# The list of routed pieces, made for all experts at once in one unit

### Which function is being tuned?

```python
xn = _layernorm(x)
# recurrence: one scan over the 1024 positions of each of 8 sequences
hidden, forget_gate, input_gate = jnp.split(xn @ W1 + b1, 3, axis=-1)
diff = softplus(-forget_gate) - softplus(-input_gate)
log_coeffs, log_values = -softplus(diff), -softplus(-diff) + log_g(hidden)
a_star = cumsum(log_coeffs)
out_h = exp(a_star + cumlogsumexp(log_values - a_star))
s = out_h @ W2 + b2
# experts
topk_ids = jnp.argmax(logits, axis=-1)            # logits = xn @ gate_w, E = 32
tokens_per_expert = jnp.zeros((E,), jnp.int32).at[topk_ids].add(1)
order = jnp.argsort(topk_ids)
g = _grouped_mm(xs[order], routed_gate_w, tokens_per_expert)
u = _grouped_mm(xs[order], routed_up_w, tokens_per_expert)
d = _grouped_mm(jax.nn.silu(g) * u, routed_down_w, tokens_per_expert)
return x + s * silu(shared_out + d[inv])
```

### What was edited?

The list isn't built expert by expert along a row any more. `numbers` now holds the piece numbers down the partitions (p and p + 32), and for each half of 32 pieces one operation compares the first pieces of all experts with them, another marks the expert whose last piece it is; one sum over the experts gives, per partition, the expert and how much smaller the piece is; a transpose of 32 x 32 blocks turns these four columns into rows, and two casts write `listed`. All of it is issued in unit 8. `after_lists` stays at unit 15. GpSimd clears `by_piece` once before the recurrence.

```diff
@@ -878,6 +878,7 @@
 
 
     KD, NB, D, B, NCH = z.KD, z.NB, z.D, z.B, z.NCH
+    assert z.E == UNIT
     CPS = z.S // CHUNK
     assert CPS == 2 and B >= 2
     UPS = CPS * NB
@@ -899,12 +900,11 @@
     b2all = place("b2all", [P, D], 142)
     hT = place("rhT", [P, 2, CHUNK], 146, F32R)
     y = place("ry", [P, TILES, D], 182)
-    numbers = k.sb("numbers", [1, z.E + z.MOST + 1])
-    last_place = k.sb("last_place", [1, z.E])
-    less = k.sb("less", [1, z.E])
-    piece_expert = k.sb("piece_expert", [1, z.E + z.MOST + 1])
-    piece_this = k.sb("piece_this", [1, z.E + z.MOST + 1])
-    piece_less = k.sb("piece_less", [1, z.E + z.MOST + 1])
+    numbers = k.sb("numbers", [UNIT, 2])
+    last_place = k.sb("last_place", [UNIT, z.E])
+    less = k.sb("less", [UNIT, z.E])
+    matches = k.sb("matches", [UNIT, 4, z.E])
+    by_piece = k.sb("by_piece", [UNIT, 4, UNIT])
     spare = place("raw_spare", [P, TILES, D], 190)
     assert KD * 3 * P <= 3 * D and TILES == 4
     raw1 = [r[:, 0:3].rearrange("p q d -> p (q d)")[:, 0:KD * 3 * P].rearrange("p (k g n) -> p k g n", k=KD, g=3)
@@ -989,8 +989,9 @@
     def gpsimd(pool, after_first):
         pool.memset(one_row[:], 1.0).then_inc(rows_set, 1)
         pool.memset(tiny[:], TINY).then_inc(rows_set, 1)
-        pool.iota(numbers[:], [[1, z.E + z.MOST + 1]], base=0, channel_multiplier=0,
+        pool.iota(numbers[:], [[UNIT, 2]], base=0, channel_multiplier=1,
                   allow_small_or_imprecise_dtypes=True).then_inc(rows_set, 1)
+        pool.memset(by_piece[:], 0.0).then_inc(rows_set, 1)
 
         def tail(U, kb):
             pool.wait_ge(scan_done, U + 1)
@@ -1123,28 +1124,26 @@
             ins.then_inc(list_step, 1)
             dve.wait_ge(list_step, steps[0])
 
-        def begin_list():
-            dve.wait_ge(rows_set, 3)
-            dve.tensor_tensor(last_place[:], plan[0:1, FIRST_PIECE], plan[0:1, FULL], ALU.add)
-            dve.tensor_scalar(less[:], plan[0:1, LAST], -1.0, float(SIZES[-1]), ALU.mult, ALU.add)
-            dve.memset(piece_expert[:], -1.0)
-            listing(dve.memset(piece_less[:], 0.0))
-
-        def list_expert(e):
-
-
-            dve.scalar_tensor_tensor(piece_expert[:], numbers[:], plan[0:1, FIRST_PIECE, e:e + 1], piece_expert[:],
-                                     ALU.is_ge, ALU.add)
-            listing(dve.tensor_scalar(piece_this[:], numbers[:], last_place[:, e:e + 1], less[:, e:e + 1],
-                                      ALU.is_equal, ALU.mult))
-            listing(dve.tensor_tensor(piece_less[:], piece_less[:], piece_this[:], ALU.add))
-
-        def end_list():
-            listing(dve.tensor_scalar(piece_less[:], piece_less[:], -1.0, float(SIZES[-1]), ALU.mult, ALU.add))
-            dve.tensor_copy(listed[:, 0], piece_expert[:]).then_inc(lists_done, 1)
-            dve.tensor_copy(listed[:, 1], piece_less[:]).then_inc(lists_done, 1)
-
-        begin_list()
+        def list_pieces():
+
+
+            dve.wait_ge(rows_set, 4)
+            dve.tensor_tensor(last_place[:], plan[0:UNIT, FIRST_PIECE], plan[0:UNIT, FULL], ALU.add)
+            dve.memset(matches[:, 0:2, 0:1], 0.0)
+            listing(dve.tensor_scalar(less[:], plan[0:UNIT, LAST], -1.0, float(SIZES[-1]), ALU.mult, ALU.add))
+            for h in range(2):
+                dve.tensor_scalar(matches[:, h, 1:z.E], plan[0:UNIT, FIRST_PIECE, 1:z.E], numbers[:, h:h + 1], None,
+                                  ALU.is_le)
+                ins = dve.scalar_tensor_tensor(matches[:, 2 + h], last_place[:], numbers[:, h:h + 1], less[:],
+                                               ALU.is_equal, ALU.mult)
+            listing(ins)
+            listing(dve.tensor_reduce(by_piece[:, :, 0], matches[:], AX_X, ALU.add))
+            listing(dve.tensor_scalar(by_piece[:, 2:4, 0], by_piece[:, 2:4, 0], -1.0, float(SIZES[-1]),
+                                      ALU.mult, ALU.add))
+            listing(dve.transpose(matches[:].rearrange("p h e -> p (h e)"), by_piece[:].rearrange("p h e -> p (h e)")))
+            for m in range(2):
+                dve.tensor_copy(listed[:, m], matches[0:1, 2 * m:2 * m + 2].rearrange("p h e -> p (h e)"))\
+                    .then_inc(lists_done, 1)
 
         def body(u0, seq, first):
             for n in range(UPS):
@@ -1171,12 +1170,10 @@
                     lo(n + EARLY)
                 if kb == 0 and lag:
                     output(seq * CPS + n // NB - 1)
-                if first and n >= NB:
-                    for e in range((n - NB) * z.E // NB, (n - NB + 1) * z.E // NB):
-                        list_expert(e)
-                    if n == UPS - 1:
-                        end_list()
-                        after_lists(dve)
+                if first and n == NB:
+                    list_pieces()
+                if first and n == UPS - 1:
+                    after_lists(dve)
                 if isinstance(seq, int) and seq == B - 1 and n == UPS - 4:
                     in_last(dve)
 
@@ -1872,7 +1869,8 @@
         token = k.sb("token", [P, z.NT], I32)
         plan = k.sb("plan", [P, 5, z.E])
         orders = k.sb("orders", [1, 5, z.E], I32)
-        listed = k.sb("listed", [1, 2, z.E + z.MOST + 1], I32)
+        assert z.E + z.MOST + 1 <= 2 * UNIT
+        listed = k.sb("listed", [1, 2, 2 * UNIT], I32)
         base = (nc.sbuf_base + 31) // 32 * 32
         xT = [k.sb(f"xT{j}", [P, 2, z.KD, CHUNK], F32R) for j in range(2)]
         assert nc.sbuf_base == base + 32 * 1024
```

### What did one profiled run look like?

How to read it: one execution, slowest core, us unless ns; L and a number is a source line. 1 busy time by engine, 2 the same in 40 slices (tenths; PEclk the granted TensorE clock), 3 DMA queues, 4 the chain that set the end, 5 groups by cost and what they waited for, 6 DMA issues and landing times.

```text
span 3891.0 us, 57779 instructions
## 1 busy us (share of the span) xinstructions
PE 3815.4 (98%) x19356; PEld 3270.5 (84%) x19359; DVE 2126.6 (55%) x3290; ACT 2006.9 (52%) x2860; POOL 721.4 (19%) x840
## 2 busy tenths in 40 slices
PE   8999999999989999999999999989999999999998
PEld 6888888888877788888888888878999999999997
DVE  5332323334256655555555555566667767677674
ACT  3222222222237677676776767764545556565553
POOL 2011010101115100000000000023333334343333
PEclk9999999999999999999999999999999999999999
DMA  5222222222231100000011000066667768787673
GB/s 172 90 91 99 92 90 83 101 93 90 73 84 47 52 33 33 32 32 32 32 55 42 32 32 32 22 230 229 220 225 234 274 214 272 238 271 254 221 272 125
DMA packets 309384, 481.11 MB, mean 124 GB/s; under 512 B 32570, under 2 KB 208827, under 8 KB 305476
## 3 DMA queue, kind: packets, MB, share of 16 engines
q1 hardware_dynamic: 271700, 361.19, 27.4%
q0 software_dynamic: 37616, 119.08, 9.0%
HBM read 364.73 MB, written 102.99 MB: 120 GB/s over the span
## 4 chain that ended last, share of the span: by engine, by line
PE 58%; DVE 4%; issue 3%; ACT 3%; DMA 2%; DVEq 1%; POOL 0%; SPq 0%; ACTq 0%; POOLq 0%
PE bank L87 14%; PE bank L89 13%; PE bank L88 13%; PE bank L1831 9%; PE bank L1208 5%; PE bank L1212 3%; DMA raw<-in_L_ffn_routed_down_w 1%; DVE wlo L1477 1%; PE bank L1781 1%; DVE yo L1729 1%; DVEq L1350 1%; DVE hs L1087 0%; DVE th L1711 0%; ACT L1054 0%; DMA harmless<-in_L_attn_x,at_x 0%
## 5 line engine op out<-in xcount | busy, mean ns | idle before, releaser
L87 PE MATMUL bank<-txT,whi 128*128 128x256 f32 (+2 forms) x2048 | 613.3, 299 | 9.7 <-DVE th L1711 4.4
L89 PE MATMUL bank<-txT,wlo 128*128 128x256 f32 (+2 forms) x2048 | 608.8, 297 | 0.0
L88 PE MATMUL bank<-txT,whi 128*128 128x256 f32 (+2 forms) x2048 | 608.7, 297 | 0.0
L87 PE MATMUL bank<-xT,w_hi 128*128 128x512 f32 x1536 | 598.6, 390 | 0.0
L88 PE MATMUL bank<-xT,w_hi 128*128 128x512 f32 x1536 | 598.3, 390 | 0.0
L89 PE MATMUL bank<-xT,w_lo 128*128 128x512 f32 x1536 | 598.2, 389 | 0.0
L1477 DVE TENSOR_TENSOR wlo<-raw,whi 128x1024 fp32r<-128x1024 f32 x372 | 445.5, 1219 | 43.7 <-ACT whi L1472 43.7
L1831 PE MATMUL bank<-whi,thT 128*128 128x512 f32 x1264 | 410.6, 396 | 9.2 <-issue 9.2
L648 DVE TENSOR_TENSOR h_act<-h_act,psU 128x512 f32<-128x512 f32 x128 | 88.1, 688 | 606.0 <-PE psU L89 603.7
L1472 ACT ACTIVATE whi<-raw 128x1024 fp32r<-128x1024 f32 x372 | 384.1, 1050 | 38.9 <-DMA raw<-in_L_ffn_routed_down_w 23.2
L87 PEld LDWEIGHTS bank<-txT,whi 128*128 128x128 f32 x2048 | 389.8, 190 | 14.8 <-DVE th L1711 7.1
(11 more groups left out here) (213 smaller groups left out, 7616.4 us busy)
## 6 DMA issues: line engine op xcount, KB each, us to landing
raw<-in_L_ffn_routed_gate_w SPq DMA_DIRECT2D x124, 512.0 KB, 3.9
raw<-in_L_ffn_routed_up_w SPq DMA_DIRECT2D x124, 512.0 KB, 5.6
raw<-in_L_ffn_routed_down_w SPq DMA_DIRECT2D x124, 512.0 KB, 5.8
xT_dram<-xT SPq DMA_DIRECT2D x16, 2048.0 KB, 6.3
xT<-xT_dram SPq DMA_DIRECT2D x14, 2048.0 KB, 8.1
xs_dram<-x_in SPq DMA_DIRECT2D x16, 1024.0 KB, 4.4
ss_dram<-y_sb SPq DMA_DIRECT2D x64, 256.0 KB, 2.0
ss_dram<-ry SPq DMA_DIRECT2D x64, 256.0 KB, 2.2
```

What stands on the lines that cost most here:

```text
L87: pe.matmul(out, w[0], x[0], start=start, stop=False)
L88: pe.matmul(out, w[0], x[1], start=False, stop=False)
L89: return pe.matmul(out, w[1], x[0], start=False, stop=stop)
```

### How fast was the old version?

| what | before |
|---|---|
| median of 3 runs | 3892.24 us (3890.81 to 3897.22) |
| the profiled execution's own time | 3892.67 us |
| its span | 3891.0 us |
| mean granted TensorE clock | 0.993 |
| PE (TensorE) busy | 3815.4 us, 98% |
| DVE (VectorE) busy | 2126.6 us, 55% |
| ACT (ScalarE) busy | 2006.9 us, 52% |
| POOL (GpSimd) busy | 721.4 us, 19% |
| chain that ended last | PE 58%, DVE 4%, issue 3%, ACT 3%, DMA 2% |

### What did the forecast say?

TensorE was taken to set the pace, except where it waits for the split state in list-building units. Waits 6.1 less 0.6 is 5.5 us, with 1.7 clock 7.2, perhaps 0.7 hidden: 3892.2 to 3884.4; predicted 3884.5 us (3881 to 3888.5).

### Did it help?

New time over old: 0.9970, so close to no change.

| what | before | after |
|---|---|---|
| median of 7 runs each | 3892.29 us (3890.81 to 3897.22) | 3882.45 us (3878.58 to 3884.41) |
| ratio, 95% interval | | 0.9970 (0.9961 to 0.9979) |
| the profiled execution's own time, its span | 3892.67, 3891.0 us | 3882.45, 3880.8 us |
| DVE busy | 2126.6 us | 2106.0 us |
| PE busy | 3815.4 us | 3813.0 us |

The page's totals show little of why: of the 10.2 us by which the span of the profiled execution fell, 2.4 are busy time of PE (TensorE), and the other 7.8 are idle time of PE that is gone.

A forecast was written before the change was run, and what follows sets the result against it.

The forecast's parts named there:

- the main mechanism: In the eight list-building units the list, about 3 us each, lengthens VectorE's chain and TensorE waits, 6.1 us together.
- Term 1: Eight list-building units: waits of 6.1 us, of which 5.5 go, plus perhaps 0.7 us hidden in matmul tails counted as busy.
- Term 2: Units after the list, unit 17 among them: the prediction's sum held no loss there.
- Term 3: Ninth unit: twelve new short operations, 2.5 to 3.3 us together, keep a TensorE wait of some 0.6 us.
- Term 4: After the last list-building unit's stall: granted clock of 0.86 over 12 us, 1.7 us of lost TensorE time to regain.
- The slower way: Ninth unit: burst stalls TensorE over 2 us, clock falls, routed transfers fall less well, 3901 us; over 0.2% slower: chance 0.04.

### Why was the prediction wrong in its size?

The kernel was forecast to become faster by 7.8 us (3884.5 us, range 3881 to 3888.5); it became faster by 11.5 us in the recurrence and by 0.30% (0.21% to 0.39%), 11.7 us, in the timings. The median of 3882.45 us still lies within the range; the ratio, which makes 3880.6 us of the time before, and the second timing of 3880.01 us lie below it. The direction and the main mechanism were right; the terms of the sum were not. (Its terms add up to 7.9 us, which gives 3884.3 us; 3884.4 was written. That slip is of no weight.)

The recurrence works in units, 16 to a sequence, numbered from 0 and counted on into the next sequence; the old list was built in units 8 to 15 of the first sequence, the new one in unit 8, the ninth. A unit "loses" what lies between the start of its last four output matmuls and that of the unit before, less the 10.88 us that TensorE needs.

**The main cause of the outcome, as forecast.** In the eight units that built the list, VectorE had 3.0 to 3.3 us of short operations in a chain of otherwise 8.8 us a unit (from one `qb` to the next, 1243.87 to 1252.64 us, in the kernel after). That made 11.6 to 11.9 us where TensorE needs 10.88, and TensorE waited for the split state in every one of them: 5.96 us lost in units 8 to 14 and 3.98 in unit 15, of 11.5 in all. With twelve row operations put back into each of units 9 to 15, beside the new list, 9.9 us came back in the recurrence and the kernel took 3891.48 us, as before. With half of them put back those units lost nothing (the kernel took 3886.17 us, 3.7 more than the kernel after; 1.0 of that lies in the recurrence, nearly all in unit 17, and the other 2.7 stayed unexplained). So it is a threshold: the room is 10.88 less 8.8, about 2 us a unit when every unit is loaded (an estimate; 1.5 us was free and 3.0 was not), and the list stood above it in eight units in a row. A single unit, with none loaded before it, takes more: unit 8 of the kernel after takes 2.5 us of output additions and 2.1 us of list without a wait.

**Term 1: the waits were summed as their rows have them, with 0.7 us for what the rows hide.** The eight waits add up to 6.1 us in the profile's rows. By the matmuls' start times these units lost 9.94 us, of which 1.4 was the clock (below), so 8.5 us were waits: 0.3 us a wait or 2.4 together were hidden, because the matmul before a wait counts as busy for 0.39 us while the next one could have started after 0.23, and from the first one after a wait to the second it is 0.34 us and not 0.23. That is 1.7 us of the miss.

**Term 2: one late unit after the list was put at nothing.** Unit 17 lost 1.57 us in the kernel before and was not in the sum. GpSimd (POOL) makes throw-away fetches there, one after the other, ahead of the copy of the scan's state; the second was issued 0.56 us before a 2 MB load and POOL waited 8.88 us. With those fetches moved to the end of the recurrence, unit 17 of the kernel before lost nothing. In the kernel after, unit 15's earlier scan puts that fetch 1.62 us ahead of the load, and its wait is 4.17 us. This part of the gain is luck of timing: with the new list moved from unit 8 to unit 15 the fetch stands 0.69 us ahead again, and unit 17 loses 1.93 us. "Issuing engines are not separate DMA queues", a section of the Trainium skill's page "DMA: Bandwidth & Descriptors", says that transfers share the same 16 DMA engines and interleave whichever engine issued them. The traces agree as far as a GpSimd fetch that overlaps a load issued by SyncE takes longer (8.88 or 4.17 us of waiting, against 3.01 and 3.02 for the fetch before it); no run left the load out.

**Term 3: unit 8 was said to keep a wait of 0.6 us.** The twelve new operations were put at 2.5 to 3.3 us by the row operations. They took 2.1 us, since an operation over 32 rows of 32 elements costs no more than one over a single row of 54, and five of the twelve wait for the one before to be complete, against eight of the old twelve. At 2.1 us the split state is ready 0.24 us before the matmul that reads it, and TensorE doesn't wait. That the edge is there was shown by building the list twice: 2.16 us lost, all in that unit. The estimate was 0.4 to 1.2 us too high, and 0.6 us of the miss is its work.

**Term 4: the clock, forecast at 1.7 us,** cost 1.4. The eight matmul starts behind the wait of unit 15 took 3.37 us in the kernel before (1331.59 to 1334.96), and 1.95 us with the fetches moved away (1330.58 to 1332.53), where the same wait of 2.26 us stands and the clock stays at 1.00. The 0.86 over 12 us, from which the 1.7 was read, also holds time in which the clock was down and TensorE still waited: from 1331.0 to 1331.5 us it was granted 0.78 and had no matmul.

Together: 7.9 us were forecast. The hidden part of the waits adds 1.7 us, unit 17 adds 1.57 and unit 8 adds 0.6, and the clock takes 0.3 away: 11.5 us.

**The slower way,** that the single burst beside the output additions stalls TensorE for over 2 us, did not come about at 2.1 us of burst; with the list built twice a wait of 1.86 us was there (2.16 us lost), without a fall of the clock.

### What carries over to other kernels?

- Work on a side engine that "runs in the shadow" is to be priced against the room of one turn of the loop, and not against the engine's share of busy time: VectorE was busy for only 55% of the span, and in the loop 3.0 us a turn cost 0.7 to 1.0 us a turn while 1.5 us cost nothing.
- Rewrite many short operations on one partition as a few on many: 96 operations of 0.21 to 0.31 us became 12 at 2.1 us together. Then look at the turn that receives them, which may be full.
- Measure a loss from the start times of the bottleneck's own instructions. The rows of waits hid 0.3 us of each wait here, 2.4 of 8.5 us.

### What did the runs show of the hardware that was not expected?

**The same wait, with and without a fall of the clock.** In the kernel before and in the one with the fetches moved away, TensorE waits for 2.26 us in unit 15 after the same run of units. PE's timeline of the kernel before, and its window from 1331 to 1335 us, where the granted clock is 0.57:

```profile
1331.59 0.79 PE L1208 MATMUL bank<-w_hi,rhT 128*128 128x512 f32 x1 [2.26 <-ACT rhT L1023]
1332.19 0.63 PE L1208 MATMUL bank<-w_lo,rhT 128*128 128x512 f32 x1
1332.61 0.63 PE L1208 MATMUL bank<-w_hi,rhT 128*128 128x512 f32 x1
```

```profile
1331.00:1335.00 4.00, 3.41 (x9) 2.70 (x10) 1.51 (x3) 3.95 (x6) 2.90 (x5) 0.57 0.26 67
```

The other kernel's, where it is 1.00:

```profile
1330.58 0.50 PE L1208 MATMUL bank<-w_hi,rhT 128*128 128x512 f32 x1 [2.26 <-ACT rhT L1023]
1330.92 0.40 PE L1208 MATMUL bank<-w_lo,rhT 128*128 128x512 f32 x1
1331.15 0.39 PE L1208 MATMUL bank<-w_hi,rhT 128*128 128x512 f32 x1
```

```profile
1330.00:1334.00 4.00, 3.42 (x15) 2.85 (x16) 1.51 (x3) 3.95 (x6) 2.89 (x5) 1.00 0.23 68
```

At the lower level (1.2 GHz) the matmuls start 0.42 to 0.43 us apart, at the upper (2.4 GHz) 0.23 us; unit 15 lost 1.4 us more with the fall than without it (3.98 against 2.56). The lower clock also followed a wait of 1.87 us in the same place with the twelve row operations put back into units 9 to 15, and it didn't follow one of 1.86 us in unit 8 with the list built twice. The Trainium skill's page "TensorE: Matmul & The Clock Gate", in "Wait — 56ns, not 53.3ns?", has 426.7 ns from start to start at 512 columns and the lower clock, and the rows agree.

**A small gather beside a large load.** In the seven profiled executions that keep the fetches in place, the wait for the second one falls into two groups: 8.57 to 8.88 us where it was issued 0.56 to 0.72 us before the 2 MB load (four of them), and 4.17 to 4.69 us where it was 1.62 to 1.75 us before it (three). The third fetch has it the other way about, 2.60 to 2.82 us against 5.04 to 5.46. POOL's hold from its first copy to the copy of the state is 22.9 us in the kernel before and 20.4 us in the kernel after. What decides it was not tried.
